# Two graph layers with layer norms: start order, message turns, and z2 of node units in blocks of 32 features

**Profile.** The page is one execution under the profiler, slowest core; times in us unless marked ns, Lnnn a source line. Parts: engine busy times, 40 slices in busy tenths (PEclk is TensorE's granted clock), DMA queues, the critical chain, the costliest instruction groups (busy, mean ns, idle before and its releaser), DMA issues.

```text
span 1072.0 us, 19889 instructions
## 1 busy us (share of the span) xinstructions
PE 947.8 (88%) x6590; PEld 728.1 (68%) x6590; DVE 839.0 (78%) x3124; ACT 653.2 (61%) x1349; POOL 646.6 (60%) x614
## 2 busy tenths in 40 slices
PE   0589999998989999999999999988879999999981
PEld 0467777777766777777677777766657777677751
DVE  3679989898876888787678787876668888999850
ACT  1457756675765676767576767675456655657440
POOL 2724445454476567767776656777434467775765
PEclk9989989898897999999899999998889999999985
DMA  4523333434343343435354434344335666553500
GB/s 129 127 69 93 93 95 116 123 108 114 93 146 105 112 129 107 135 105 149 106 153 125 123 102 121 113 129 129 117 108 151 187 171 168 143 152 94 141 28 21
DMA packets 131786, 126.82 MB, mean 118 GB/s; under 512 B 104975, under 2 KB 108001, under 8 KB 131587
## 3 DMA queue, kind: packets, MB, share of 16 engines
q1 hardware_dynamic: 112484, 96.65, 30.2%
q0 software_dynamic: 19200, 28.89, 11.0%
HBM read 76.68 MB, written 49.57 MB: 118 GB/s over the span
## 4 chain that ended last, share of the span: by engine, by line
PE 59%; DVE 25%; ACT 8%; issue 4%; SPq 1%; POOL 1%; DMA 0%; POOLq 0%; DVEq 0%; ACTq 0%
PE N L590 23%; PE F L573 15%; PE F L567 7%; DVE st L980 6%; PE F L683 5%; DVE S L1068 5%; PE F L584 4%; PE F L576 4%; DVE z L1120 2%; ACT z L798 2%; DVE hits L1046 2%; DVE R L1035 2%; ACT state L781 2%; POOL out L515 1%; ACT zx L843 1%
## 5 line engine op out<-in xcount | busy, mean ns | idle before, releaser
L497 POOL DMA_INDIRECT G<-neigh_table,q_idx x300 | 315.4, 1051 | 184.4 <-issue 85.6
L482 POOL DMA_INDIRECT xg<-in_x,x_idx x200 | 217.7, 1089 | 182.1 <-ACT zx L843 105.4
L1035 DVE TENSOR_TENSOR R<-R,N 128x480 f32<-128x480 f32 x200 | 124.1, 642 | 73.6 <-PE N L590 73.6
L980 DVE BATCH_NORM_STATS2 st<-R 128x6 f32<-128x96 f32 x1000 | 164.4, 243 | 4.3 <-DVE R L1035 0.5
L798 ACT ACTIVATE z<-R,shift,rstd 128x96 f32<-128x96 f32 x400 | 156.9, 458 | 17.6 <-DVE shift L1012 17.6
L806 ACT ACTIVATE h<-F,bias 96x640 f32<-96x640 f32 x80 | 58.9, 785 | 137.6 <-PE F L683 137.6
L515 POOL DMA_INDIRECT out<-R,end_idx x100 | 111.1, 1111 | 48.9 <-issue 28.3
L1068 DVE TENSOR_TENSOR_SCAN S<-same,S,state 97x640 f32<-97x640 bf16 x60 | 93.0, 1549 | 31.7 <-ACT state L781 29.7
L584 PE MATMUL F<-h,WS 97*97 97x512 f32 (+1 forms) x320 | 101.3, 445 | 15.6 <-ACT h L806 15.6
L781 ACT ACTIVATE gb<-F 97x640 f32<-97x640 f32 x100 | 70.0, 700 | 68.0 <-PE F L567 52.4
L781 ACT ACTIVATE ga<-F 97x640 f32<-97x640 f32 x100 | 69.8, 698 | 53.3 <-PE F L567 35.9
(11 more groups left out here) (140 smaller groups left out, 1845.4 us busy)
## 6 DMA issues: line engine op xcount, KB each, us to landing
R<-in_x SPq DMA_DIRECT2D x40, 480.0 KB
out<-R SPq DMA_DIRECT2D x40, 480.0 KB, 2.8
neigh_table<-T SPq DMA_DIRECT2D x60, 240.0 KB, 2.5
TD<-neigh_table SPq DMA_DIRECT2D x60, 240.0 KB, 4.0
x_slots<-xg SPq DMA_DIRECT2D x20, 480.0 KB, 4.4
G<-neigh_table,q_idx POOLq DMA_INDIRECT x300
XS<-x_slots SPq DMA_DIRECT2D x20, 240.0 KB, 4.8
R<-x_slots SPq DMA_DIRECT2D x10, 480.0 KB
```

What stands on the lines that cost most here:

```text
L482: pool.indirect_dma_start(out=xg[:, u, k, :], out_offset=None, in_=x, in_offset=bass.IndirectOffsetOnAxis(ap=x_idx[:, n * UNIT + k:n * UNI ...
L497: pool.indirect_dma_start(out=G[:, c % GB, k, :], out_offset=None, in_=table[l], in_offset=bass.IndirectOffsetOnAxis(ap=q_idx[:, c * HALF ...
L980: last = nc.vector.bn_stats(st[:, col + k, :], rows[:, k, :])
L1035: nc.vector.tensor_tensor(to, rows, Nb[f"N{k}"][:, 0:HALF * H].rearrange("p (t f) -> p t f", f=H), ALU.add).then_inc(done[f"N{k}"], 1)
```

**Old kernel.**

- median of 3 runs: 1078.27 us (1069.95 to 1091.6)
- profiled execution: 1073.82 us, span 1072.0 us
- busy: PE, DVE, ACT, POOL: 947.8, 839.0, 653.2, 646.6 us
- chain that ended last: PE 59%, DVE 25%, ACT 8%, issue 4%
- busy of 180 us, from 420 to 600 us: PE 176.46, DVE 145.57, ACT 121.98, POOL 134.53
- busy of 250 us, from 75 to 325 us (load stage): PE 225.36, DVE 219.74, ACT 168.79, POOL 125.76
- mean of one: drain with a bias (L806), 32x32 turn of 5 tiles (L1029): 785 ns, 670 ns
- mean of one: drain without (L781, ga), scan (L1068): 698 ns, 1549 ns

**Task.**

```python
h = relu(layernorm(x))
for i in range(3):                          # three sage layers, same weights
    s = segment_sum(h[src], dst); deg = segment_sum(1, dst)
    h_new = h @ W_self.T + b + (s / max(deg, 1)) @ W_neigh.T
    h = relu(h_new) if i < 2 else h_new
x = x + h
h = relu(layernorm(x))
msg = relu(h[src] + edge_attr @ W_edge.T + b_edge)
g = (1 + eps) * h + segment_sum(msg, dst)
x = x + relu(g @ W1.T + b1) @ W2.T + b2
```

**Change tried.** Three parts. (1) Start: weights and biases are loaded from ScalarE's queue; statistics, moments and turning of unit 0 stand ahead of the edges' keys on VectorE; TensorE prepares the keys inside turn 0, and the search begins in turn 1. (2) The messages begin at turn 38 instead of 36; the scatter leaves out two tiles with no edges; the moments take a shorter polynomial. (3) In turn 1 and turns 12 to 38, ScalarE normalises all ten z2 tiles, ahead of the next unit's z1; VectorE turns them in 32x32 blocks; TensorE multiplies the blocks with W1S4; ScalarE adds the bias and puts the columns back in order.

```diff
-SEARCH = 0
+SEARCH = 1
-LAST = LOAD + 34
+LAST = LOAD + 36
+def by_blocks(turn):
+    return 1 <= turn < LAST + 1 and within(turn, LOAD) is None
 # GpSimd, scatter
-                    for k in range(u * HALF, (u + 1) * HALF):
+                    for k in range(u * HALF, min((u + 1) * HALF, scattered_tiles(unit))):
 # TensorE
+            def blocks(names, w, zt):
+                for j in range(H // 32):
+                    for i in range(4):
+                        rows, lo = slice(32 * i, 32 * i + 32), 512 * (i % 2)
+                        last = nc.tensor.matmul(F[names[i // 2]][0:H, lo:lo + COLS // 2], w[rows, j, :],
+                                                zt[rows, j].rearrange("p t r -> p (t r)"),
+                                                start=j == 0, stop=j == H // 32 - 1)
+                        if j == H // 32 - 1 and i % 2:
+                            last.then_inc(full[names[i // 2]], 1)
...
                     second_layer("F1", 1)
+                    if turn == 0:
+                        edge_keys()
...
-                if second:
-                    pe.wait_ge(z2_dve, before + 1)
+                if second and by_blocks(turn):
+                    pe.wait_ge(z2t_full, turned(turn))
+                    claim("F2", turn, "w1")
+                    claim("F1", turn, "w1")
+                    blocks(("F2", "F1"), W1S4, z2t)
+                elif second:
+                    pe.wait_ge(z2_dve, dve_turns(turn))
                     claim("F2", turn, "z2")
                     transposes("F2", z2[:, 0:HALF, :])
...
                     pe.wait_ge(done["F2"], nth("F2", turn, "w1"))
+                    if by_blocks(turn):
+                        pe.wait_ge(done["F1"], nth("F1", turn, "w1"))
 # ScalarE
+            def drain_w1(name, k, turn):
+                act.wait_ge(full[name], nth(name, turn, "w1"))
+                nc.scalar.activation(g_by_block[0:H, 2 * k:2 * k + 2],
+                                     F[name][0:H, :].rearrange("p (b c) -> p b c", b=2)[:, :, 0:COLS // 2]
+                                     .rearrange("p b (t r) -> p b t r", r=32),
+                                     ACT.Relu, bias=bias1[:]).then_inc(done[name], 1)
...
-                    tiles = [("z1", k) for k in range(UNIT)] + tiles
+                    ahead = [("z1", k) for k in range(UNIT)]
+                    tiles = tiles + ahead if by_blocks(turn) else ahead + tiles
...
+                if by_blocks(turn):
+                    normalise(9)
+                    drain_w1("F2", 0, turn)
+                    drain_w1("F1", 1, turn)
                 normalise_rest(held)
 # VectorE
+            def turn_z2(turn, half):
+                dve.wait_ge(z2_act, act_halves(turn - 1) + half + 1)
+                tiles = slice(half * HALF, (half + 1) * HALF)
+                nc.vector.transpose(z2t[:, :, tiles].rearrange("p j t r -> p t j r"),
+                                    z2[:, tiles, 0:H].rearrange("p t (j r) -> p t j r", r=32)).then_inc(z2t_full, 1)
...
                 for u in range(2):
+                    if by_blocks(turn):
+                        turn_z2(turn, u)
                     if l is not None:
                         mean_rows(turn, l, 2 * pair + u)
-                    if unit + 1 < PAIRS:
+                    if ahead and not by_blocks(turn):
                         turn_rows(unit + 1, u)
...
                     if first:
                         add_rows(k, turn, "first", own_rows(unit, k), own_rows(unit, k))
+                    if ahead and by_blocks(turn):
+                        turn_rows(unit + 1, k)
```

More of the change, by code:

```diff
@@ L50 @@
 RSQRT_MAGIC = float(0x5F1FFFF9 - (1 << 22) - (1 << 30))
-RSQRT_K, RSQRT_C = 0.703952253, 0.703952253 * 2.38924456
+ROOT_S, ROOT_A, ROOT_B, ROOT_C, ROOT_D = 0.93455798, -3.15709914, 2.91682318, -0.67225251, 0.94598957
 KEY_COLS = (0, P + 1, 2 * (P + 1), 512, 512 + P + 1)
@@ L90, in uses @@
     if turn < 0:
-        u["F0"], u["N0"] = ["weights"], ["rows", "dkeys"]
+        u["F0"] = ["weights"]
         return u
+    if turn == 0:
+        u["N0"] = ["rows", "dkeys"]
     if first:
@@ L108, in uses @@
     if second:
-        u["F2"] += ["z2", "w1"]
-        u["F1"] += ["z2", "w1"]
+        u["F2"] += ["w1"] if by_blocks(turn) else ["z2", "w1"]
+        u["F1"] += ["w1"] if by_blocks(turn) else ["z2", "w1"]
     if within(turn, SEARCH) is not None:
@@ L134, in nth, with scattered_tiles @@
     return COUNT[name, turn, what]
+def scattered_tiles(unit):
+    return max(0, min(UNIT, FULL_ROWS + 1 - (unit - PAIRS) * UNIT))
 def stored(unit):
@@ L141, in stored @@
         return 16 * (unit // RING + 1)
-    return 16 * UNIT * ((unit - PAIRS) // RING + 1)
+    return 16 * sum(scattered_tiles(u) for u in range(PAIRS, unit + 1) if u % RING == unit % RING)
 def act_tiles(turn):
@@ L149, in act_tiles, with act_halves, dve_turns, turned @@
         return range(0)
-    return range(HALF, UNIT)
-def act_turns(turn):
-    return len([t for t in range(turn + 1) if act_tiles(t)])
+    return range(0 if by_blocks(turn) else HALF, UNIT)
+def act_halves(turn):
+    return sum(len(act_tiles(t)) // HALF for t in range(turn + 1))
+def dve_turns(turn):
+    return len([t for t in range(1, turn + 1) if len(act_tiles(t)) < UNIT])
+def turned(turn):
+    return 2 * len([t for t in range(turn + 1) if by_blocks(t)])
 def sides_normalised(turn):
@@ L215, in build @@
         W4 = sb("W4", [P, H // 32, H])
+        W1S4 = sb("W1S4", [P, H // 32, H])
         bias = sb("bias", [H, 1])
+        bias1 = sb("bias1", [H, 1])
         z2 = sb("z2", [P, UNIT, K1])
@@ L222, in build @@
         hb = sb("hb", [K1, COLS])
-        ga = sb("ga", [K1, COLS])
-        gb = sb("gb", [K1, COLS])
+        gab = sb("gab", [K1, 2, COLS])
+        ga, gb = gab[:, 0], gab[:, 1]
+        g_by_block = gab[:].rearrange("p k (t i r) -> p i (k t) r", i=4, r=32)
         ea = sb("ea", [K1, 2, COLS])
@@ L233, in build @@
         TD = sb("TD", [P, 3, 2, HALF, H])
+        z2t = TD[:, 0].rearrange("p u t f -> p (u t f)").rearrange("p (j t r) -> p j t r", j=H // 32, r=32)
         S = sb("S", [K1, 2, COLS])
@@ L252, in build @@
         z1t_full = sem("z1t_full")
+        z2t_full = sem("z2t_full")
         z2_act = sem("z2_act")
@@ L321, in _ @@
         def _(sp):
-            for n, w in enumerate((w_self, w_neigh, w_edge, w1, w2)):
-                sp.dma_start(w_raw[:, n, :], w).then_inc(loaded_w, 16)
             sp.dma_start(own_rows(0), unit_rows(x, 0)).then_inc(x_in[0], 16)
@@ L334, in _ @@
                 sp.dma_start(own_rows(unit), unit_rows(x, unit)).then_inc(x_in[unit], 16)
[L335 to L339, removed]
             first = SLOTS - COLS
@@ L600, in _, with edge_keys @@
             last.then_inc(full["F0"], 1)
[L602 to L610, removed]
-            pe.wait_ge(done["F0"], 1)
-            pe.wait_ge(weights_sb, 1)
-            pe.wait_ge(loaded_b, 16 * 7)
-            pe.wait_ge(consts_dve, 3)
+            pe.wait_ge(done["F0"], 1)
+            pe.wait_ge(loaded_b, 16 * 8)
+            pe.wait_ge(consts_dve, 4)
+            def edge_keys():
+                pe.wait_ge(rows_ready, 1)
+                for k in range(3):
+                    last = nc.tensor.transpose(Nb["N0"][:, k * ETILES:(k + 1) * ETILES],
+                                               rows_f[:, k, :] if k < 2 else keys[:, 0:P], ident[0:ETILES, 0:ETILES])
+                last.then_inc(full["N0"], 1)
+                pe.wait_ge(consts_pool, 8)
+                claim("N0", 0, "dkeys")
+                nc.tensor.matmul(Nb["N0"][0:ETILES, 0:P + 1], deltas[:], keys[:], start=True, stop=True)\
+                    .then_inc(full["N0"], 1)
+                pe.wait_ge(weights_sb, 2)
             def spread_src(turn, group, u):
@@ L679, in _ @@
                     claim("F1", turn, "h1")
[L680 to L687, removed]
+                    blocks(("F0", "F1"), W4, z1t)
                 elif first:
@@ L738, in _ @@
                     tall("N1", hb, WS[:, 0:H], H)
-                if second:
+                if second and not by_blocks(turn):
                     if act_tiles(turn):
-                        pe.wait_ge(z2_act, act_turns(turn))
+                        pe.wait_ge(z2_act, act_halves(turn))
                     claim("F1", turn, "z2")
@@ L782, in drain @@
                     .then_inc(done[name], 1)
+            for n, w in enumerate((w_self, w_neigh, w_edge, w1, w2)):
+                act.dma_start(w_raw[:, n, :], w).then_inc(loaded_w, 16)
+            act.dma_start(bias[:], b_self.rearrange("(f a) -> f a", a=1)).then_inc(loaded_b, 16)
+            act.dma_start(bias1[:], b1.rearrange("(f a) -> f a", a=1)).then_inc(loaded_b, 16)
+            act.dma_start(eps1[:], eps.rearrange("(a f) -> a f", a=1).broadcast_to([P, 1])).then_inc(loaded_b, 16)
+            act.wait_ge(consts_dve, 3)
+            for m, b in ((WS, b_self), (WE, b_edge), (W1, b1), (W1S, b1), (W2, b2)):
```

(92 more changed lines are left out.)

**Forecast.** Outside the load stage TensorE bounds the turn at 17.8 us, but the change makes a ring of 18.9. 1078 - 14 (start) - 5 (scatters, moments) + 25 (ring) = 1084, said as 1080 us, range 1042 to 1115.

**Outcome.** Slower: a run takes 3.3% more time than it did.

The changed kernel takes 1112.51 us (median of 4 runs, 1104.81 to 1126.21) against 1077.21 us before: ratio 1.0327, 95% interval 1.0233 to 1.0421, so 3.3% slower. A few executions fell in a slower state (here 1126.21 us; of the run with the messages put back, 1121.44 us): the medians count them, the ratios leave them out. The profiled execution spans 1110.9 us against 1072.0.

What follows compares the result with a forecast made beforehand.

Steps and rivals of the forecast that it cites:

- the ring: Chain of waits through VectorE, ScalarE and TensorE per layer turn: 18.9 us against 17.8, some 20 us more over 20.
- the start: TensorE's first blocks, waiting until 33.48 us before, would be allowed at about 19.5, so 14 us go.
- the smaller parts: Two scatters less and a shorter moments chain give 5 us; turn 0's keys move to later turns, about even.
- the lower clock: TensorE's added gaps lower its clock: 2 us more in 20 turns gives 1120 us, the strongest way to slower.
- the sum: Whole kernel: 1078 - 14 - 5 + 25 = 1084 us, given as 1080.
- The four turns without a layer: Turns with no second or third layer step: 18 us against 16 to 18, some 5 us more over all such turns.
- TensorE's own busy time: One set of blocks replaces z2 transposes and W1 products in 28 turns: some 1.5 us less per turn, lost in waits.
- A wash: Messages two turns later move work from turns near 27 us to turns near 16, with no net change.

**Why the prediction was right in its range and wrong in its middle.**

The prediction gave 1080 us, range 1042 to 1115, and 0.28 for slower by over 2%. The kernel takes 1112.5 us, 3.3% slower: inside the range, near its upper end. That it lies inside is partly luck: the ring cost about half of what was forecast and the start and the smaller parts gave less, while the lower clock, left out of the sum, cost some 23 to 35 us; the figure named for the lower clock, 1120 us, lay outside the range.

**The main cause.** z2 by blocks ties VectorE, ScalarE and TensorE into one ring per turn, a chain of waits that leads back to its own start, and the waits that it leaves on TensorE lower its clock. The 20 turns that run the second and third layer took 403.6 us together instead of 357.0. With z2 alone put back to the old way the kernel took 1064.6 us instead of 1112.5. With the ring left as it is and TensorE's waits filled with idle matmuls, 1083.7 us. With z2 by blocks and the ring 1.6 us shorter (half of VectorE's statistics moved into its idle time), 1054.8 us, 0.9805 of the time before.

**The ring: right in kind, a little oversized.** The prediction added it up as 18.9 us per layer turn against 17.8 before. At whole clock a turn takes 18.34 us, so the 20 layer turns lose some 11 us by it (20 x 0.57), where 20 were forecast. The sum went from the shift to the blocks by all ten z2 tiles, their turn and what stands ahead of the blocks, 7.1 us; the chain measured there, 6.8 us, runs by the second scan and 20 products in TensorE's queue, and the z2 turn is done 0.65 us before. The four turns without a layer among turns 12 to 35 took 79.0 us against 71.0, with granted clocks of 0.74 to 0.82, where 5 us more in all such turns were forecast. TensorE's own busy time did fall, from 17.56 to 16.93 us a turn (0.63, where 1.5 were forecast), and it bought nothing: with 0.84 us of extra busy time on TensorE the turn still took 18.35 us.

**The clock: the step that failed.** The prediction kept the lower clock out of the sum, as the strongest way to slower, with 2 us in each of 20 turns and 1120 us. It is what happened. In 13 of 20 layer turns of the profiled execution the clock fell for part of the turn, and most of those took 21 to 21.6 us. The layer turns grew by 46.6 us together (403.6 against 357.0), 2.3 us each; with the waits filled they took 369.0 us, 34.6 less. So about three quarters is the clock and a quarter the ring. In another execution of the same layer turns (that with only the messages put back) 8 of 20 fell and the turns took 391.9 us, which makes the clock two thirds of the loss. The profile before had a warning: of its four turns without a layer, two had a granted clock of 0.72 and 0.74. The other two waited as well and kept 1.00.

The waits that did it are short: 0.69 to 0.75 and 0.39 us for the two scans and up to 0.32 us for the drains, in a turn of 18 to 21 us. The Trainium skill, in "TensorE: Matmul & The Clock Gate", section "A second HAM failure mode: psum-queue depth-cycling", tells of a kernel whose short idle times between groups of matmuls make the clock swing between its two levels. The traces agree: with the waits named the clock went between 1.00 and 0.51 within one turn, and fell in 13 of 20 layer turns of one execution and 8 of another; with the waits filled (0.27 and 0.17 us of them left at the scans of a turn) or the ring shortened (0.21 and 0.32 us left) it stayed whole in 19 of 20.

**The start.** 14 us were forecast for the earlier first blocks; they came 12.5 us earlier (21.02 against 33.48 us). The load stage ended 20.6 us earlier in the profiled executions, but part of that is the clock's: in the kernel before, three load turns at part clock took 25 us and the others about 22. In the four other runs with the new start it ended between 272.9 and 286.6 us, against 275.8 here and 296.4 before. Start, scatters, moments and moved messages together, with z2 put back, are worth 10.7 us (1064.6 against 1075.3 in the same comparison, 95% interval of the ratio 0.9756 to 0.9943), where the prediction counted 19.

**The messages.** "A wash" was right: with the messages alone put back to turn 36 the kernel took 1110.3 us, 25.8 us more in turns 36 to 38 and 26.6 us less behind them.

**Left open.** What the scatters and the shorter moments give by themselves was not tried, nor why the half-clock stretches begin in one turn and not in the next with the same waits: TensorE waited 11.2 and 11.1 us for the scans of ten layer turns in the two executions named, and the clock fell in 6 of these turns in the one and in 4 in the other.

**What to carry to other kernels.**

When work is taken off the engine that bounds a turn, follow the chain of releases once around the turn to itself: if that ring is longer than the engine's own work, the saving turns into waits, and where the engine is TensorE, short waits can cost half its clock as well. Put the price of that clock into the sum, not into the outliers, when the trace before shows it in turns with waits. The ring gets shorter when work that doesn't depend on it (here, statistics of a unit two ahead) moves into a waiting engine's idle time.

**What was not expected of the hardware.**

- More work made the kernel faster: four idle matmuls a turn (1.36 us of rows) took it from 1112.5 to 1083.7 us, as the clock stayed at 2.4 GHz in 19 of 20 layer turns.
- With waits of at most 0.8 us each, some 1.4 us in a turn of 18.3, the clock fell in 13 of 20 turns of one execution and 8 of another; the fall shown lasted 6.9 us (448.30 to 455.20 us) although TensorE was busy all through it.
- Some 3 us per turn came of such a fall (21.2 to 21.6 against 18.34 us), since the half-speed stretch lay on the ring: blocks of 3.53 instead of 1.87 us, products of 2.38 instead of 1.33 us.
